# Storing destination rows three chunks behind the loads instead of two in a graph network kernel

### What does this kernel compute?

```python
h = jnp.maximum(_layernorm(x, axis=-1), 0.0)
x = x + L0(h, edge_index, edge_attr)      # below
h = jnp.maximum(_layernorm(x, axis=-1), 0.0)
x = x + relu(concatenate([h, mean_over_edges(h[src] -> dst)]) @ W + b)

# L0
msg = relu(x[src] + edge_attr @ W_edge) + EPS_MSG
exp_s = exp(msg - segment_max(msg, dst)[dst])
alpha = exp_s / (segment_sum(exp_s, dst)[dst] + EPS_SOFTMAX)
out = segment_sum(msg * alpha, dst) + x
h = out @ W1
h = (h - mean(h, 0)) * rsqrt(var(h, 0) + BN_EPS) * gamma + beta
return relu(h) @ W2
```

### What was edited?

Only the step of the sync engine's program for DESTS differs: the store is for the chunk three behind the one that is loaded, and the stage gets a third step after its last load, so that all chunks are stored.

```diff
             def dest_io(at):
                 if at(0) and not early(at(0)):
                     load_dest(at(0))
-                if at(-2):
-                    store_dest(at(-2))
+                if at(-3):
+                    store_dest(at(-3))
                 for c in range(4):
                     if at(1 - c) and at(2 - c) is None:
                         load2_early(c)
 
-            run(e, DESTS, dest_io, lag=2, lead=2)
+            run(e, DESTS, dest_io, lag=3, lead=2)
```

### Where does the old version spend its time?

How to read it: one execution, slowest core, us unless ns; L and a number is a source line. 1 busy time by engine, 2 the same in 40 slices (tenths; PEclk the granted TensorE clock), 3 DMA queues, 4 the chain that set the end, 5 groups by cost and what they waited for, 6 DMA issues and landing times. The chain is left out here.

```text
span 1471.1 us, 23077 instructions
## 1 busy us (share of the span) xinstructions
PE 999.2 (68%) x6779; PEld 808.4 (55%) x6779; DVE 1144.1 (78%) x1292; ACT 860.3 (58%) x2161; POOL 989.7 (67%) x1052
## 2 busy tenths in 40 slices
PE   2566666665011133235899999999998898888971
PEld 2555656544011122233678787878777676776761
DVE  5799998698999974543688888888888488887780
ACT  3688887454288874342466666666666355555440
POOL 2777777677876777777677777777720057776665
PEclk9899999899555556556699999999999699999885
DMA  2888888997981124335255677777765345554520
GB/s 77 267 289 282 283 280 273 266 252 211 409 332 55 50 64 135 108 105 190 94 197 195 210 232 237 222 233 237 233 209 175 112 148 155 169 170 142 162 71 17
DMA packets 148048, 277.57 MB, mean 189 GB/s; under 512 B 51449, under 2 KB 81503, under 8 KB 147871
## 3 DMA queue, kind: packets, MB, share of 16 engines
q1 hardware_dynamic: 112510, 226.81, 45.9%
q0 software_dynamic: 34720, 49.90, 12.6%
q10 hardware_dynamic: 768, 0.30, 0.1%
HBM read 156.48 MB, written 121.97 MB: 189 GB/s over the span
## 5 line engine op out<-in xcount | busy, mean ns | idle before, releaser
L839 PEld LDWEIGHTS psum<-w_sb,yb 128*128 128x128 f32 x2352 | 284.8, 198 | 81.8 <-issue 73.5
L455 POOL DMA_INDIRECT out_dram<-reg_m,put_idx x196 | 194.7, 993 | 184.7 <-issue 165.8
L839 PE MATMUL psum<-w_sb,yb 128*128 128x64 f32 x2352 | 297.6, 281 | 20.5 <-DVE x1b L1486 15.3
L1075 ACT ACTIVATE yb<-psum,vecs 128x1024 f32<-128x1024 f32 (+1 forms) x154 | 179.4, 1165 | 130.1 <-PE psum L797 129.3
L412 POOL DMA_INDIRECT gb<-in_x_dram,dst_idx x196 | 199.5, 1018 | 67.5 <-issue 61.6
L412 POOL DMA_INDIRECT gb<-in_x_dram,src_idx x196 | 185.6, 947 | 82.0 <-issue 59.4
L438 POOL DMA_INDIRECT agg_tab<-reg_m,put_idx x196 | 196.0, 1000 | 64.4 <-issue 64.4
L412 POOL DMA_INDIRECT gb<-agg_tab,src_idx x196 | 185.4, 946 | 62.4 <-issue 59.4
L693 PE MATMUL psum<-hb 128*128 128x129 f32 x784 | 103.9, 287 | 85.0 <-DVE hb L1219 81.5
L868 PE MATMUL psum<-wa_blk,h1t 128*128 128x128 f32 x980 | 152.9, 288 | 0.3 <-ACT h1t L1082 0.3
L868 PEld LDWEIGHTS psum<-wa_blk,h1t 128*128 128x128 f32 x980 | 129.2, 197 | 37.1 <-ACT h1t L1082 35.6
(11 more groups left out here) (187 smaller groups left out, 2274.2 us busy)
## 6 DMA issues: line engine op xcount, KB each, us to landing
reg_a<-in_x_dram SPq DMA_DIRECT2D x98, 512.0 KB, 6.0
ht_node<-reg_m SPq DMA_DIRECT2D x49, 512.0 KB
reg_a<-ht_node SPq DMA_DIRECT2D x49, 512.0 KB
agg_tab<-zeros SPq DMA_DIRECT2D x50, 500.0 KB, 9.2
out_dram<-reg_a SPq DMA_DIRECT2D x48, 512.0 KB, 3.0
xb<-x_src SPq DMA_DIRECT2D x28, 448.0 KB, 4.4
xb<-x_dst SPq DMA_DIRECT2D x28, 448.0 KB, 3.7
x_src<-gb POOLq DMA_DIRECT2D x14, 448.0 KB, 6.0
```

What stands on the lines that cost most here:

```text
L455: e.indirect_dma_start(out, bass.IndirectOffsetOnAxis(ap=put_idx[:, tile_cols(c, t)], axis=0), dest_x1[c % 4][:, t * D:(t + 1) * D], None, ...
L839: mm = e.matmul(w_bank(ch, u)[:, (2 * j + a) * D:(2 * j + a + 1) * D], yb[u][:, (a * 4 + j) * P:(a * 4 + j + 1) * P], w2_sb[:, :], start=T ...
L1075: e.activation(yb[u][:, :].rearrange("p (a q) -> p a q", a=2)[:, :, 0:n * P], ps_z[:, :, 0:n * P], ACT.Relu, bias=shift_c, scale=scale_c). ...
```

### What were the times without the change?

| | before |
|---|---|
| median of three runs | 1471.26 us |
| profiled execution | 1472.78 us |
| its span | 1471.1 us |
| TensorE matmul busy | 999.2 us (68%) |
| VectorE busy | 1144.1 us (78%) |
| ScalarE busy | 860.3 us (58%) |
| GpSimd busy | 989.7 us (67%) |
| mean granted TensorE clock | 0.848 |

### Did it help?

Change in run time: -3.7%.

| | before | after |
|---|---|---|
| median of three runs | 1471.26 us | 1416.98 us (1415.52 to 1419.84) |
| ratio after to before | | 0.9627, 95% interval 0.9584 to 0.9670 |
| profiled execution, its span | 1472.78, 1471.1 us | 1416.98, 1415.3 us |
| VectorE busy | 1144.1 us | 1143.8 us |
| stage of the destination rows, first row_sum to the last batch norm value (L1423) | 151.8 us | 94.1 us |

A forecast was written before the change was run, and what follows sets the result against it. In the first destination pass, VectorE and a load that comes too late were taken to bound each chunk together. 1471.3 less 56 us gives 1415, plus 2 us for clock and DMA overlap: 1417 us, range 1406 to 1434.

The forecast's parts named there:

- The load goes out only behind a store whose wait ends with the step: First pass over destination rows: load of chunk c+1 issues behind the store of c-2; row_sum idles 5.50 us, steps 10.7 us.
- The hb slot, the buffer that ScalarE writes and the store reads, is freed no later: Destination stage: the store of c-2 still goes out right after its sum, the load ahead waiting only for a past centring.
- 5.7 to 6.0 us a step: Destination stage after the change: load landing 5.5 us, work 5.3 us, ScalarE's loop about 5.6 us, plus some contention.
- 8 us of other waits coming back: Destination stage: of 64.5 us of load waits in 11 steps, about 0.7 us a step returns, so about 56 us go.
- The gain passes to the end: Stages after the destination rows: they follow in order, set by TensorE, busy 100.00 and 89.17 of 100 us.
- less 2 us for the clock: Whole kernel: 2 us added to the forecast time for the clock and DMA overlap.
- GpSimd's gather for the last stage ends well before its last chunks are wanted: Last stage: GpSimd's gather was claimed to end well before that stage's last chunks are wanted; no size given.
- The strongest rival, at 1482 us: Destination stage: store and load slow each other, ScalarE's hb write waits, plus 1 us a step; chance of slower 0.02.

### Why the predicted time was right, and which step was mis-sized

The forecast was 1417 us with 1406 to 1434 as its range; measured were 1416.98 us, a ratio of 0.9627 (0.9584 to 0.9670). The main cause is an order in one instruction stream: the load of the next chunk stood behind a store that waits for the last VectorE operation of the step, so VectorE paid the store's issue and the load's whole trip in every step. In the trace VectorE's idling for this load fell from 64.5 to 6.2 us, 58.3 us, and the stage from 151.8 to 94.1 us. That the sum of the forecast met the median to the microsecond is luck: the three runs spread over 4.3 us, and the 8 us forecast to come back as 0.7 us in each of 11 steps came as 0.24 us in the steady steps and a single wait of 4.43 us.

- **The load goes out only behind a store whose wait ends with the step: right, and tested.** With only the wait for the sum put back and the store in its new place, the idling rose to 43.1 us and the kernel took 1449.05 us, 0.9831 of the kernel before: over half of the gain gone. Of the remaining 21.4 us to the 64.5 of before, 16.5 are the store's issue and its bytes ahead of a load that was already late, and 4.9 are the last load, which no longer stood directly behind two node loads. With the store cut to a seventh and the old order, 50.8 us of idling stayed and the kernel took 1452.95 us. So the bytes are worth at most 14 us, and the wait is the larger part. The Trainium skill says under "DMA: Bandwidth & Descriptors", section "Anatomy of one DMA", that semaphore waits are served on the issuing sequencer and not by the DMA engines. The trace agrees: before, the store went out 0.2 us after the sum ended (606.16 against 605.98) and the load, whose own wait had ended with a centring at 603.8, only 1.27 us behind the store (607.43).
- **The hb slot, the buffer that ScalarE writes and the store reads, is freed no later: right.** The store of a chunk went out 0.2 us after its sum before and after (606.16 against 605.98; 590.93 against 590.75). ScalarE's waits for a landing store were 1.4 us before and 2.2 us after.
- **"5.7 to 6.0 us a step", and 8 us of other waits coming back: the step was mis-sized, the sum came out.** The steady step is 5.54 us, and no contention shows in it. The trace has it as a loop through ScalarE: centring from 592.98, square from 594.11, scale from 594.96 to 598.40, and the next centring, which waits for it, from 598.52, after 0.24 us of idling. That the load does not set the step was shown by a store four chunks behind: the load went out 2.2 us ahead of the store and the step stayed 5.54 us. That ScalarE does is read from the trace; no run made it faster. The 8 us came back all the same, 6.2 us as waits for the load and 2.0 us more before the centring. They weren't spread over the steps: 4.43 us fell before the last row_sum, where two 512 KB node loads for the next stage stand directly ahead of the last destination load. With the store four behind, that load went out earlier, the wait was gone and the stage 5.1 us shorter. The stage as a whole fell by 57.7 us and not by 56.3 (58.3 less 2.0), since VectorE's three waits for TensorE behind the last chunk fell from 3.9 to 2.4 us.
- **"The gain passes to the end", less 2 us for the clock: right in size, its cause not shown.** Behind the stage the profiled execution took 783.9 us against 781.6. The 425 us behind the stage have the same granted clock, 0.96; the rest is 2.3 us longer at 0.86 against 0.89. In the profiles of the four experiments the part behind the stage took 777.6 to 781.6 us, so executions differ by some 4 us here, and that the change costs these 2.3 us isn't shown.
- **"GpSimd's gather for the last stage ends well before its last chunks are wanted": right, with less room now.** The gather did not move with the stage: its last chunk was written out at 1080.0 us before and at 1079.8 after. The sync engine's first load from it went out at 1113.26 before and at 1053.87 after, so the gather now runs on for 26 us into the last stage. Its last chunk is loaded only at 1336.5, and no VectorE wait for these rows shows in the trace after the change.
- **The strongest rival, at 1482 us, that VectorE's wait moves whole to ScalarE through a slower landing of the store: not at this distance.** The store landed a median 4.4 us after issue against 4.2 before. It does happen when the store is put five chunks behind: then ScalarE waited 39.5 us for landing stores, VectorE 43.8 us for ScalarE, the step was 9.9 us, and the kernel took 1446.84 us.

### What carries over to other kernels?

When one engine issues both loads and stores, read in the timeline at which wait each issue was held, and put a load ahead of a store if the load's own wait ends sooner. The distance has an optimum, and what bounds it is the other buffer: two behind held the load (10.7 us a step), three and four gave 5.54 us, five held the store and so ScalarE (9.9 us). Before moving such an order, add up the next engine's loop, as here ScalarE's, since that is where the step will stop; and look at the ends of the stage, where the loads of the next one stand in the same stream. That four is better than three rests on the two profiled stages (89.0 against 94.1 us); the times of the whole kernel don't separate them.

### What did the runs show of the hardware?

- Where VectorE waited for it, a load of 448 KB was used 3.9 to 5.6 us after its issue (median 4.3, ten steps) with a 448 KB store just ahead of it, 3.1 to 3.8 us (median 3.4, ten steps) with a 64 KB store ahead, and 3.5 to 4.0 us (median 3.7, ten steps) with the 448 KB store just behind it. By the medians, the whole store ahead costs the load 0.6 to 0.9 us, less than the 2.6 us by which the landing of the two stores differs (4.2 and 1.6 us).
- The cut store of 64 KB landed a median 1.6 us after its issue, the whole one of 448 KB 4.2 us. The Trainium skill gives, under "DMA: Bandwidth & Descriptors", section "Anatomy of one DMA", about 2.0 us as the fixed part of a transfer on the GpSimd path. These stores are issued by the sync engine, and the measured 1.6 us lies below that.
- A destination load with two node loads of 512 KB directly ahead of it on the same engine was used later: 7.5 us after its issue in the kernel after the change (604.25 to 611.79), 6.3 us in the kernel before (661.90 to 668.21).
